# Sinkhorn rounds regrouped: five single chains of 4, 4, 4, 2 and 2 tiles in place of three pairs of half chains

## The diff under test

There are five groups, each one chain without halves. Tiles 0 to 3 get their rounds in steps 2 and 3, tiles 4 to 7 in steps 4 and 5, tiles 8 to 11 in steps 6 and 7. The half rounds in a step are 23 in blocks f = 4 to 10, 14 before `td_f` (L1191) and 13 after it, or what is left in the chain's second step. Tiles 12 and 13 (`BESIDE`) run beside the third chain in the down product of step 7 and beside tiles 14 and 15 (`ALONE`) in the tail; when tiles 12 and 13 are done, the last two go on alone, with the mixing of 12 and 13 put between their instructions. VectorE mixes tiles 12 to 15, ScalarE and TensorE tiles 0 to 11.

```diff
-GROUPS = ((0, 4), (4, 10), (10, 16))
-CHAIN_STEPS = ((2, 3, 4), (5, 6, 7))
-CHAIN_F = ((1, 0, 1, 0, 2, 2, 2, 2, 2, 2, 2), (1, 0, 1, 0, 2, 2, 2, 2, 2, 2, 2))
-CHAIN_DOWN = ((8, 9), (8, 9))
-TAIL_BESIDE = 60
-EARLY = GROUPS[-1][0]
+GROUPS = ((0, 4), (4, 8), (8, 12), (12, 14), (14, 16))
+CHAIN_STEPS = ((2, 3), (4, 5), (6, 7))
+CHAIN_F = (0, 0, 0, 0, 3, 3, 3, 3, 4, 3, 4)
+CHAIN_DOWN = (14, 13)
+BESIDE, ALONE = 3, 4
+TAIL_BESIDE = 30
-ACT_LATE = 3
+ACT_TILES = GROUPS[BESIDE][0]
...
-                halves = [half for a, e in GROUPS for half in ((a, (a + e) // 2), ((a + e) // 2, e))]
-                rounds = [half_rounds(half) for half in halves]
-                issued = [0] * len(halves)
+                rounds = [half_rounds(group) for group in GROUPS]
+                issued = [0] * len(GROUPS)
...
                 def advance(groups, k, beside=()):
-                    which = [h for g in groups for h in (2 * g, 2 * g + 1) if issued[h] < whole]
-                    for _ in range(min(3 * k, whole - min((issued[h] for h in which), default=whole))):
-                        for h in which:
-                            if issued[h]:
-                                dve.wait_ge(round_step[h], issued[h])
-                            next(rounds[h]).then_inc(round_step[h], 1)
-                            issued[h] += 1
-                        next(iter(beside), None)
+                    which = [g for g in groups if issued[g] < whole]
+                    turns = iter(beside)
+                    for _ in range(min(3 * k, whole - max((issued[g] for g in which), default=whole))):
+                        for g in which:
+                            if issued[g]:
+                                dve.wait_ge(round_step[g], issued[g])
+                            next(rounds[g]).then_inc(round_step[g], 1)
+                            issued[g] += 1
+                        next(turns, None)
...
                         for g, steps in enumerate(CHAIN_STEPS):
-                            if n in steps and (f >= 2 or n > steps[0]):
-                                advance((g,), CHAIN_F[g][f])
+                            if n in steps:
+                                advance((g,), CHAIN_F[f])
...
-                            advance((g,), CHAIN_DOWN[g][0])
+                            advance((g, BESIDE) if n == N1 - 1 else (g,), CHAIN_DOWN[0])
...
-                            advance((g,), 2 * ROUNDS if last else CHAIN_DOWN[g][1])
+                            advance((g, BESIDE) if n == N1 - 1 else (g,), 2 * ROUNDS if last else CHAIN_DOWN[1])
...
-                last = len(GROUPS) - 1
-                advance((last,), TAIL_BESIDE, pre_streams(N1 - 1, 1))
-                advance((last,), 2 * ROUNDS)
-                gated(GROUPS[last])
-                dve.wait_ge(tail_in[last], loaded[last])
-                finish(mixing(range(EARLY + ACT_LATE, NT), in_tail))
+                advance((BESIDE, ALONE), TAIL_BESIDE, pre_streams(N1 - 1, 1))
+                advance((BESIDE, ALONE), 2 * ROUNDS)
+                gated(GROUPS[BESIDE])
+                dve.wait_ge(tail_in[BESIDE], loaded[BESIDE])
+                advance((ALONE,), 2 * ROUNDS, mixing(range(*GROUPS[BESIDE]), in_tail))
+                gated(GROUPS[ALONE])
+                finish(mixing(range(*GROUPS[ALONE]), in_tail))
```

More of the change, by code:

```diff
@@ L342, in build @@
             to_act, from_act, chain = (sem(n) for n in "to_act from_act chain".split())
-            round_step = [sem(f"round_step{h}") for h in range(2 * len(GROUPS))]
+            round_step = [sem(f"round_step{g}") for g in range(len(GROUPS))]
             xp_up, xp_ps, xp_sb, yb_ps = (sem(n) for n in "xp_up xp_ps xp_sb yb_ps".split())
@@ L369, in rows_of @@
                 return P if f < FT - 1 else FL
-            kept = [*range(EARLY + ACT_LATE)]
             group_of = [g for g, (first, end) in enumerate(GROUPS) for _ in range(first, end)]
@@ L391, in late_sum @@
             def late_sum(t):
-                return (p_gu[:, 0], p_gu[:, 1], p_m1)[t - EARLY - ACT_LATE]
+                if t - ACT_TILES < 2:
+                    return p_gu[:, t - ACT_TILES].rearrange("p w n -> p (w n)")
+                return (p_m1, p_a)[t - ACT_TILES - 2][:]
             block = sems.enter_context(nc.Block())
@@ L525, in _ @@
                 load_tail()
-                for t in kept[:EARLY]:
+                for t in range(ACT_TILES - 1):
                     tail_store(t, mix_sb, t + 1)
[L528 to L532, removed]
+                for t in range(ACT_TILES, NT - T1):
+                    tail_store(t, mixed, t - ACT_TILES + 1)
+                tail_store(ACT_TILES - 1, mix_sb, ACT_TILES)
+                for t in range(NT - T1, NT):
+                    tail_store(t, mixed, t - ACT_TILES + 1)
                 sp.wait_ge(tail_out, NT * 16)
@@ L953, in sums_out @@
                     nc.scalar.copy(tail_mix(t), p_y[:, t % 2, :]).then_inc(mix_sb, 1)
-                for t in kept:
+                for t in range(ACT_TILES):
                     terms(t)
-                    if t not in (0, EARLY):
+                    if t:
                         sums_out(t - 1)
@@ L962, in _ @@
                         y_out(N1 - 1)
-                    if t in (EARLY - 1, kept[-1]):
-                        sums_out(t)
+                sums_out(ACT_TILES - 1)
             @block.vector
@@ L1130, in mixing @@
                         y_t, mix_t, begun = place(t)
-                        dve.wait_ge(xb_ps, t - EARLY - ACT_LATE + 1)
+                        dve.wait_ge(xb_ps, t - ACT_TILES + 1)
                         for k in range(4):
@@ L1143, in in_tail @@
                     sums = late_sum(t)
-                    return tail_y(t), tail_mix(t), (sums[:] if t == NT - 1 else sums.rearrange("p w n -> p (w n)"))
+                    return tail_y(t), tail_mix(t), sums
                 def finish(turns):
@@ L1667, in begin @@
                     return nc.tensor.matmul(sums, ident32[:], tail_mix(t), start=False,
-                                            stop=t >= EARLY + ACT_LATE, skip_group_check=True)
+                                            stop=t >= ACT_TILES, skip_group_check=True)
                 def mix(t):
@@ L1685, in _ @@
                     if t == 3:
[L1686 to L1689, removed]
+                        pe.wait_ge(lg_up, N1)
+                        for late in range(ACT_TILES, NT):
+                            begin(late, late_sum(late)).then_inc(xb_ps, 1)
 def kernel(**inputs):
```

## What the kernel has to compute

```python
x = x + _L0_ffn_ref(_L0_cond_ref(x, ...), ...)              # adapter, then a 4-bit linear layer
c = _L1_cond_ref(x, ..., itok_B_2_6, 0)                     # gated FFN with per-sequence adapters
# _L1_ffn_ref(c): n = 4 streams of C = 128
x_norm = c * rsqrt(mean(c * c) + RMS_EPS)
H_res = sinkhorn_log(x_norm @ W_res.T + H_res_base)         # 4x4 per token, 50 iterations
H_pre = softmax(x_norm @ W_pre.T + H_pre_base); H_post = softmax(x_norm @ W_post.T + H_post_base)
H_res = (1 - g) * I + g * H_res                             # g = sigmoid(gate)
y = einsum('btnc,btn->btc', streams, H_pre) @ W_branch
out = x + einsum('btij,btjc->btic', H_res, streams) + einsum('btc,btn->btnc', y, H_post)
```

## The kernel as it stood

| what | value |
|---|---|
| time, median of 3 runs | 672.46 us (670.64 to 677.76) |
| the profiled execution, its own time | 675.73 us |
| its span; mean granted TensorE clock | 674.1 us; 0.954 |
| TensorE matmul busy | 610.4 us (91%) |
| VectorE busy | 457.6 us (68%) |
| ScalarE busy / GpSimd busy | 302.5 us (45%) / 187.3 us (28%) |
| chain that ended last | TensorE 46%, VectorE 17% |
| Sinkhorn instructions on VectorE | 1764 (3 lines, 588 each), 97 to 100 us busy a line |
| tail: rounds of the last group / VectorE mixing three tiles | from 576.22 us to 653.45 us / from 653.91 us to 667.67 us |
| tail: last ScalarE copy (tile 12) ends | 671.63 us |

### Its profile

The page is one execution under the profiler, slowest core; times in us unless marked ns, Lnnn a source line. Parts: engine busy times, 40 slices in busy tenths (PEclk is TensorE's granted clock), DMA queues, the critical chain, the costliest instruction groups (busy, mean ns, idle before and its releaser), DMA issues.

```text
span 674.1 us, 17248 instructions
## 1 busy us (share of the span) xinstructions
PE 610.4 (91%) x5412; PEld 433.3 (64%) x5412; DVE 457.6 (68%) x2266; ACT 302.5 (45%) x720; POOL 187.3 (28%) x256
## 2 busy tenths in 40 slices
PE   6999679699999999999989999997999996999718
PEld 2445345498589578678758868855876873565303
DVE  4874676265235028758846965992895798999996
ACT  2464566155152234334324424422433443889517
POOL 5568896242213204203202212210320220000000
PEclk9999689799999999999989999997999999899959
DMA  7879875945722742632452362283246217711102
GB/s 279 315 255 316 298 274 128 253 134 181 163 61 62 164 109 62 152 120 55 124 156 50 78 175 71 59 179 94 64 108 152 64 41 231 270 48 48 47 0 94
DMA packets 72966, 93.34 MB, mean 138 GB/s; under 512 B 43180, under 2 KB 50988, under 8 KB 72756
## 3 DMA queue, kind: packets, MB, share of 16 engines
q1 hardware_dynamic: 64820, 67.26, 33.6%
q0 software_dynamic: 4224, 16.88, 9.8%
q10 hardware_dynamic: 3840, 8.13, 3.5%
HBM read 74.33 MB, written 17.92 MB: 137 GB/s over the span
## 4 chain that ended last, share of the span: by engine, by line
PE 46%; DVE 17%; issue 9%; SPq 7%; DMA 7%; POOLq 5%; ACT 4%; POOL 3%; ACTq 0%; DVEq 0%
PE p_gu L1400 17%; PE p_y L1456 12%; PE p_y L1400 6%; DMA bg<-b_tab 5%; POOLq L582 4%; SPq L215 4%; DVE sums L1075 4%; DVE inv L1077 4%; DVE hr L1078 4%; PE p_a L1478 3%; SPq L212 2%; PE p_y L1675 2%; PE p_gu L1407 2%; DMA a0f<-in_a 1%; PE p_a L1371 1%
## 5 line engine op out<-in xcount | busy, mean ns | idle before, releaser
L634 POOL TENSOR_TENSOR acts<-prod,acts 128x256 f16<-128x256 f32 (+1 forms) x88 | 65.4, 744 | 307.3 <-ACT acts L710 306.6
L1456 PE MATMUL p_y<-wd,acts 128*128 128x512 f16 (+1 forms) x528 | 118.1, 379 | 0.0
L1400 PE MATMUL p_gu<-xs,wg 128*128 128x256 f16 (+1 forms) x768 | 97.5, 278 | 13.9 <-issue 7.3
L1078 DVE TENSOR_TENSOR hr<-hr,inv 128x48 f32<-128x48 f32 (+1 forms) x588 | 99.9, 210 | 0.0
L1077 DVE RECIPROCAL inv<-sums 128x12 f32<-128x12 f32 (+1 forms) x588 | 98.1, 208 | 0.0
L1075 DVE TENSOR_REDUCE sums<-hr 128x12 f32<-128x48 f32 (+1 forms) x588 | 97.4, 206 | 0.7
L1400 PE MATMUL p_gu<-xs,wu 128*128 128x256 f16 (+1 forms) x768 | 97.3, 278 | 0.0
L1159 DVE SCALAR_TENSOR_TENSOR prod<-p_gu,sil 128x256 f32<-128x256 f32 x64 | 27.2, 425 | 99.4 <-ACT sil L754 96.7
L1400 PEld LDWEIGHTS p_gu<-xs,wg 128*128 128x128 f16 (+1 forms) x768 | 74.2, 103 | 24.1 <-issue 15.5
L1456 PEld LDWEIGHTS p_y<-wd,acts 128*128 128x128 f16 (+1 forms) x528 | 50.4, 98 | 56.5
L1400 PEld LDWEIGHTS p_gu<-xs,wu 128*128 128x128 f16 (+1 forms) x768 | 73.4, 103 | 7.7
(11 more groups left out here) (195 smaller groups left out, 912.6 us busy)
## 6 DMA issues: line engine op xcount, KB each, us to landing
bg<-b_tab POOLq DMA_DIRECT2D x36, 344.0 KB, 7.4
bg<-b_tab SPq DMA_DIRECT2D x32, 344.0 KB, 6.9
ad<-a_tab SPq DMA_DIRECT2D x64, 88.0 KB, 2.3
ag<-a_tab SPq DMA_DIRECT2D x72, 64.0 KB, 2.2
bd<-b_tab SPq DMA_DIRECT2D x64, 67.0 KB, 2.3
xT<-in_xT SPq DMA_DIRECT2D x4, 1024.0 KB, 8.6
base_tok<-room SPq DMA_DIRECT2D x14, 256.0 KB, 9.8
stage<-in_b1t SPq DMA_DIRECT2D x4, 816.0 KB, 11.4
```

Source lines behind the costliest of these rows:

```text
L634: pool.tensor_tensor(acts[0:m, 1, f, :], prod[0:m, (par * FT + f) % 2, :], acts[0:m, 0, f, :], ALU.subtract).then_inc(act_lo, 1)
L1078: yield nc.vector.tensor_tensor(h, h, inv[:, tiles].unsqueeze(3 if rows else 2).broadcast_to(shape), ALU.mult)
L1400: nc.tensor.matmul(slot[0:m, tab, :], w[:, sw, i, f * P:f * P + m], xs1[:, par, sx, i, :], start=(k == 0 and i == 0), stop=(k == 2 and i = ...
L1456: nc.tensor.matmul(p_y[:, t, :], acts[0:m, sx, i, t * P:(t + 1) * P], wd[0:m, sw, i, :], start=(i == 0 and k == 0), stop=False)
```

## Forecast, written ahead of the run

VectorE was taken to bound the steps at 61 us against TensorE's 48. The steps add 74 us, the tail gives back 12, net 62 us more: 734 us, range 710 to 752 us.

## Timing with the edit

Change in run time: +5.8%.

| | before | after |
|---|---|---|
| time, median | 671.55 us (668.99 to 677.76) | 711.40 us (709.87 to 714.40) |
| ratio, 95% interval | | 1.0585 (1.0502 to 1.0667) |
| span of the profiled execution | 674.1 us | 708.7 us |
| six steps, from L1063 in step 2 to L1063 in the tail | 246.44 to 569.85: 323.4 us | 244.61 to 617.14: 372.5 us |
| rest, from L1063 in the tail to the end | 104.3 us | 91.6 us |

The kernel is 39.9 us slower. In the two profiled executions the six steps in which the chains run lose 49.1 us, the tail wins 12.7 us, and what lies ahead of them differs by 1.8 us.

What follows compares the result with a forecast made beforehand.

Steps and rivals of the forecast that it cites:

- The prediction's core: In the steps: VectorE would need 61 us a step against 48 on TensorE, so VectorE would set the pace.
- a half round of four tiles: On VectorE in the steps: estimated at 0.78 us as a single chain, 50 of them making 39 us a step.
- VectorE's other work: In a step without rounds: 12.6 us in the first four blocks and about 9.6 us in the rest.
- the additions of the six steps: Step 2 adds about 16 us, steps 3 to 6 some 12 each, step 7 some 9: 74 us.
- The step that failed: TensorE's pace in the steps, about 48 us, from L1063 starting at 521.61 and 569.85 us.
- The tail: After the steps: 51 us of paired rounds, 22 us beside mixing, 9 us last mixing; the span shortens by 12 us.
- VectorE's mixing: At the tail's end: the last two tiles mixed in 9 us, VectorE ending near 659 us instead of 667.7.
- ScalarE's share: In the tail: ScalarE's twelve tiles, which ended last at 671.6 us, would no longer end last.
- only three blocks ahead of `prod`: In the steps: TensorE runs only three blocks ahead of VectorE, so it waits; no separate size given.
- a single chain gains nothing from its smaller count of instructions: On VectorE: three dependent instructions on two tiles take 0.70 us, so four tiles cost what six did.
- The rival way to a faster kernel: Single-chain instructions follow at half the distance, steps keep TensorE's pace, tail wins 12 us: 660 us; faster by over 1%: 0.04.

## Review

### Why the prediction was right in kind and too high by 22 us

The main cause of the slowdown: three chains of 98 half rounds, where there were two, are put into the same six steps, and as single chains of four tiles each half round costs slightly more on VectorE (0.82 us on average) than one of six tiles in two alternating chains did (0.77 us). VectorE then needs 62 us for a step that took TensorE 53. With the half rounds cut to the former 33 a step or fewer in the first four steps (so that part of the normalisation of tiles 0 to 7 is left out), these steps fell from 250.3 to 220.1 us, about where they were before (222.4), and the kernel from 711.4 to 679.2 us.

- The prediction's core was that a step turns from TensorE's to VectorE's pace, at 61 us. Right: 62.1 us measured. It took 0.78 us for a half round of four tiles, from three dependent instructions on two tiles; it was 0.82 on average. VectorE's other work came out about as summed: 62.1 less 49 half rounds at 0.82 leaves 21.9 us, against 22.2. (Two sums in it are slightly off: 33.7 less 31 times 0.77 is 9.8 and not 9.6, and the additions of the six steps make 73 and not 74.)
- The step that failed was TensorE's pace, "about 48 us a step", read from two starts of one instruction. The second of the two was in the tail, where that instruction (L1063) comes ahead of every `prod`; in a step it comes behind two of them, so that interval was two blocks short. The other five steps of the kernel before took 52.6 to 60.3 us; in two of them, 56.7 and 60.3 us, TensorE stood idle at the head of a step, and the slower kernel, with steps even at 62 us, hides that too. The mean of the six was 53.9 us. So the steps lost 49.1 us where 74 were forecast, and that makes the error. With 53.9 in place of 48 the same sum gives six times 7.1, 43 us for the steps, and about 703 us in all.
- That the time still lies in the stated range, 1.4 us above its lower end, is luck: with VectorE's step at the forecast 61 us instead of 62.1, the six steps would have taken 6.6 us less and the time would have been below the range.
- The tail was forecast to win 12 us and won 12.7. VectorE's mixing ended 89.1 us after L1063 where 89.2 was forecast, and ScalarE's share no longer ended last.
- TensorE was said to wait because it runs only three blocks ahead of `prod`. That wait was 2.3 us; it waited 39.5 us in the down product for `td_s`, a result of VectorE ahead of which fourteen half rounds were put. With eight of them moved behind it the wait moved to `prod` (26.2 us), and the kernel took 708.0 us, 3 us less, with a ratio to the kernel before (1.0486, 1.0422 to 1.055) whose interval overlaps that of the change (1.0502 to 1.0667). Which wait shows depends on the order, but with single chains VectorE's work fills the step in either.
- The prediction said that a single chain gains nothing from its smaller count of instructions. It loses: with the chains cut in two again, all else as after, the kernel took 696.2 us, and with the eight half rounds moved as well 685.6 us. Single chains alone in the old groups made the old kernel 20 us slower, 16 of them in the tail and only 4 in the steps. So in the steps neither part alone makes the loss: single chains at the old number of half rounds cost 3.8 us, the larger number in alternating, better placed chains 24.3, both together 49.1. The sum of the rows fits this (an estimate): with 22 us of other work, 33 half rounds of four tiles make a VectorE step of 45 us at 0.70 us each and 49 at 0.82, both under TensorE's 53; 49 half rounds make 56 and 62.
- The rival way to a faster kernel, dependent instructions of one chain following each other as closely as alternating ones, didn't occur: 0.25 to 0.30 us from start to start in a single chain of four tiles, where two alternating chains of two tiles start two instructions in 0.23 to 0.25.

The Trainium skill, "VectorE: DVE Perf Modes", section "Rules for kernel authors", advises for chained instructions to minimise their count, not their semaphores. Here the measurements differ: in the old groups half the count of Sinkhorn instructions took 20 us longer, as instructions that don't depend on one another overlap in these traces and dependent ones don't. The same page's section "The DRAIN you can't avoid" says that the next instruction starts earlier when it isn't held; the trace agrees for the alternating chains, where two sums of 0.19 us lie within 0.32 us.

### What to carry to other kernels

Small dependent VectorE instructions cost mostly latency (here 0.70 us a half round for two tiles and about 0.95 for six, three times the data): keep two independent chains alternating, and don't count a merged chain as a saving before its half round has been timed. Before work goes from a tail into steps that another engine paces, sum what the engine that gets it already does in one step, waits included, against the true length of that step, measured between the same points of two steps in the middle. When a new wait shows up, moving work around it may only move the wait; cutting the work itself down tells whether the engine is full.

### What the runs showed of the hardware

**Merged and alternating chains.** A half round (three dependent instructions) took 0.70 us for two alternating chains of two tiles, as long as for a single chain of two (the last rounds of the kernel after): the second chain rode along at no cost. It took 0.77 us for two chains of three, 0.82 on average for one of four, and 0.91 to 0.99 for one of six.

**TensorE after a wait.** Granted clock (the number behind those of POOL in each row) in four stretches of step 6 of the kernel after: the end of its work, the wait for `td_s`, the work right behind it, and what follows.

```profile
530.00:538.50 8.50, 8.50 (x93) 5.32 (x93) 7.37 (x32) 0.00 (x0) 2.08 (x4) 1.00 1.01 262
538.50:545.30 6.80, 0.27 (x2) 0.00 (x0) 5.36 (x22) 0.76 (x2) 0.00 (x0) 0.79 0.73 119
545.30:549.60 4.30, 4.27 (x18) 1.92 (x19) 3.75 (x16) 0.58 (x1) 0.00 (x0) 0.53 0.11 21
549.60:557.14 7.54, 7.54 (x83) 6.42 (x80) 6.13 (x25) 3.42 (x10) 0.05 (x1) 1.00 0.17 42
```

Busy at full clock, 6.6 us idle, and then 0.53, close to the lower level of 1.2 GHz, for the next 4.3 us. The nine matmuls of the down product there took 3.89 us in all; the same nine took 2.11 us in the kernel before at full clock (342.31 us). So this wait of TensorE cost 1.8 us more than its length.

**A VectorE multiply behind a GpSimd instruction.** The kernel before, in step 7, both engines:

```profile
541.62 0.79 DVE L1078 TENSOR_TENSOR hr<-hr,inv 128x48 f32<-128x48 f32 x2
541.68 0.68 POOL L634 TENSOR_TENSOR acts<-prod,acts 128x256 f16<-128x256 f32 x1 [1.84 <-ACT acts L710]
```

Two multiplies that elsewhere take 0.33 us together took 0.79 when GpSimd's multiply started between them; the second ended with GpSimd's. The longest multiply of the rounds was 0.678 us in the kernel before and 0.281 us in the kernel after, where none ran into this. That isn't the single chain's doing: with single chains in the old groups the longest took 0.770 us, so it depends on where the multiplies fall beside GpSimd's instruction. What the change gained by escaping it no run tested. The Trainium skill, "SBUF — State Buffer", section "Who interferes with whom", says that a VectorE instruction with two SBUF inputs and a GpSimd instruction that reads SBUF exclude each other, the later one waiting; the trace agrees, with the 0.79 us.
